# Products of a zero matrix ahead of 17 waits of TensorE, in a five-part block on one core

**Profile.** How to read it: one execution, slowest core, us unless ns; L and a number is a source line. 1 busy time by engine, 2 the same in 40 slices (tenths; PEclk the granted TensorE clock), 3 DMA queues, 4 the chain that set the end, 5 groups by cost and what they waited for, 6 DMA issues and landing times.

```text
span 5183.1 us, 52394 instructions
## 1 busy us (share of the span) xinstructions
PE 4011.8 (77%) x17422; PEld 1999.5 (39%) x17452; DVE 4052.1 (78%) x5964; ACT 2380.5 (46%) x4341; POOL 1569.0 (30%) x1035
## 2 busy tenths in 40 slices
PE   3455788878888888887888888787888888787777
PEld 2122434434343434334343434434343443434243
DVE  5486878879787888879798887978788887977522
ACT  1333454544545454444544454454545445453322
POOL 0142424323242423324142332324142332414100
PEclk9677889989988998989898999999999899988776
DMA  1475666667676676767667676766667576766400
GB/s 53 122 168 138 159 157 146 157 148 168 161 165 151 156 160 140 173 150 171 151 148 167 145 163 155 168 149 163 156 154 158 141 169 161 169 151 154 99 21 27
DMA packets 241427, 753.30 MB, mean 145 GB/s; under 512 B 37650, under 2 KB 132659, under 8 KB 171524
## 3 DMA queue, kind: packets, MB, share of 16 engines
q1 hardware_dynamic: 241156, 749.95, 62.4%
HBM read 647.30 MB, written 101.71 MB: 145 GB/s over the span
## 4 chain that ended last, share of the span: by engine, by line
PE 34%; DVE 32%; ACT 11%; issue 9%; DMA 6%; POOL 5%; SPq 2%; another core or an unknown queue 0%; DVEq 0%; ACTq 0%; POOLq 0%
DVE state L1402 8%; DVE u L1397 6%; PE m L959 5%; POOL state L595 5%; DVE mt L1490 4%; DMA state<-dtx_scratch 4%; PE m L933 4%; PE m L970 4%; PE pd L1134 3%; ACT shared L835 2%; PE y L1013 2%; PE pu L1111 2%; DVE front L1224 2%; SPq L451 2%; DVE front L1339 2%
## 5 line engine op out<-in xcount | busy, mean ns | idle before, releaser
L595 POOL TENSOR_TENSOR state<-state,bc 128x1024 f32<-128x1024 f32 x512 | 1205.1, 2355 | 2073.8 <-DVE u L1397 2073.8
L1402 DVE TENSOR_TENSOR_SCAN state<-decay,u 128x1024 f32<-128x1024 f32 x512 | 1168.1, 2281 | 39.5 <-ACT decay L765 29.7
L933 PE MATMUL m<-w_gu,hats_m 128*128 128x480 f32 (+1 forms) x1536 | 691.5, 591 | 96.3 <-DVE front L1315 91.6
L765 ACT ACTIVATE decay<-decay,a_neg 128x511 f32<-128x511 f32 x1024 | 682.8, 714 | 48.3 <-DMA decay<-dt_scratch 48.2
L1397 DVE TENSOR_TENSOR u<-state,bc 128x1024 f32<-128x1024 f32 x512 | 648.7, 1267 | 38.3 <-DMA state<-dtx_scratch 33.9
L1013 PE MATMUL y<-state,sel 128*32 128x512 f32 x2048 | 299.4, 659 | 285.0 <-POOL state L595 284.8
L959 PE MATMUL m<-w_dn,front 128*128 128x256 f32 (+1 forms) x1536 | 439.5, 433 | 70.2 <-ACT front L701 70.2
L933 PEld LDWEIGHTS m<-w_gu,hats_m 128*128 128x128 f32 x1536 | 288.3, 198 | 443.8 <-issue 253.0
L959 PEld LDWEIGHTS m<-w_dn,front 128*128 128x128 f32 (+1 forms) x1536 | 304.3, 210 | 196.1 <-ACT front L701 102.3
L970 PE MATMUL m<-hats_m,w_in 128*128 128x512 f32 x512 | 301.6, 722 | 34.6 <-DVE front L1356 14.9
L682 ACT ACTIVATE front<-m 128x240 f32<-128x240 f32 (+1 forms) x384 | 139.4, 363 | 399.8 <-PE m L933 377.7
(11 more groups left out here) (253 smaller groups left out, 7100.9 us busy)
## 6 DMA issues: line engine op xcount, KB each, us to landing
decay<-dt_scratch SPq DMA_DIRECT2D x256, 1024.0 KB, 7.2
state<-dtx_scratch SPq DMA_DIRECT2D x256, 1024.0 KB, 11.4
qk_scratch<-shared SPq DMA_DIRECT2D x64, 384.0 KB, 3.0
shared<-qk_scratch SPq DMA_DIRECT2D x384, 64.0 KB
kh<-qk_scratch SPq DMA_DIRECT2D x384, 64.0 KB
xs_scratch<-front SPq DMA_DIRECT2D x16, 1024.0 KB, 6.0
dt_scratch<-front SPq DMA_DIRECT2D x256, 64.0 KB, 1.9
dtx_scratch<-hats_m SPq DMA_DIRECT2D x256, 64.0 KB, 1.7
```

The source lines that it names most:

```text
L595: eng.tensor_tensor(st, st, bc[:, 1:2, :].to_broadcast([P, WIDE, L]), ALU.mult).then_inc(scan_pool.sem, scan_pool.step(f"c{r}{h}"))
L765: ins = eng.activation(d, d, ACT.Exp, scale=a_neg[:, g:g + 1])
L933: mm = eng.matmul(f.bank(f"gu{t}{p}")[:, 0:2 * width], f.norm.hat_t[:, k, t * P:(t + 1) * P], w_gu[:, k, 2 * lo:2 * (lo + width)], start=( ...
L1402: eng.tensor_tensor_scan(st, decay[:, n % ND, h * WIDE * L:(h + 1) * WIDE * L], u[:, :], 0.0, ALU.mult, ALU.add).then_inc(scan_dve.sem, sc ...
```

**Starting point.**

| what | value |
|---|---|
| median of 3 runs | 5173.97 us (5161.23 to 5183.81) |
| profiled execution, its own time | 5184.91 us |
| its span | 5183.1 us |
| TensorE matmul busy | 4011.8 us (77%), 17422 instructions |
| VectorE busy | 4052.1 us (78%) |
| ScalarE busy | 2380.5 us (46%) |
| GpSimd busy | 1569.0 us (30%) |
| mean granted TensorE clock | 0.886 |

**Computes.**

```python
def reference(...):
    x = x + 0.5 * _L0_ffn_ref(_layernorm(x), w_gate, w_up, w_down)
    x = x + _L0_attn_ref(_layernorm(x), W_in, conv_w, conv_b, W_x, W_dt, b_dt, A_log, D, W_out)
    x = x + 0.5 * _L0_ffn_ref(_layernorm(x), w_gate, w_up, w_down)
    x = x + 0.5 * _L1_ffn_ref(_layernorm(x), base_w, base_b, lora_A, lora_B, router_w, router_b)
    x = x + _L1_attn_ref(_layernorm(x), Wq, bq, Wk, bk, Wv, bv, Wo, bo)
    x = x + 0.5 * _L1_ffn_ref(_layernorm(x), base_w, base_b, lora_A, lora_B, router_w, router_b)
    return x

# the scan of _L0_attn_ref
def step(h, inputs):
    dt_t, x_t, B_t, C_t = inputs
    h = jnp.exp(dt_t[..., None] * A) * h + (dt_t * x_t)[..., None] * B_t[:, None, :]
    y = jnp.einsum('bds,bs->bd', h, C_t)
    return (h, y)
```

**Modification.** A matrix of zeros is made, and at 17 named places TensorE multiplies it into a bank that it has open for sums of its own, which adds zero to them. A product has 128 x 128 zeros as its weights and 512 columns of bf16, with `start=False`, so it changes no value. `keep` gives them only while `Y` (between the opening product and the fourth sum) or else `PD` (in attention, between values or transposed sums) is open; with neither open it gives none. The dictionary `KEEP` says how many; all other places that call `keep` get none. All 17 together are 77 products a sequence at most. Every call stands ahead of the wait of its place. The planned order and all else stay.

```diff
+        zero16 = sb("zero16", [P, P], BF16)
...
+        KEEP = {"a": 1, "back gu22": 5, "e230": 5, "lora0 x": 10, "s012": 3, "s122": 3, "s131": 3, "s230": 21, "sum1": 2, "sum10": 3,
+                "sum11": 3, "sum12": 2, "sum2": 2, "sum3": 5, "sum6": 2, "sum7": 3, "sum9": 4}
...
+            eng.memset(zero16[:, :], 0.0)
...
+            mine = {"y": False, "pd": False}
+
+            def keep(site):
+
+                bank = Y if mine["y"] else PD if mine["pd"] else None
+                for _ in range(KEEP.get(site, 0) if bank is not None else 0):
+                    eng.matmul(bank[:, :].rearrange("p (o l) -> p o l", o=L // P), zero16[:, :],
+                               minus16[:, :].rearrange("p (o l) -> p o l", o=1).to_broadcast([P, L // P, P]),
+                               start=False, stop=False, skip_group_check=True)
...
             def ffn(front, r, q, n):
+                own = "front" if front else "back"
...
+                        keep(f"{own} gu{t}{p}")
                         free(f"gu{t}{p}")
...
                         eng.matmul(Y[:, :], diag[:, c, :], skip[:, c, :], start=True, stop=False, skip_group_check=True
                                    ).then_inc(scan_pe.sem, scan_pe.step(f"skip{c}"))
+                        mine["y"] = True
+                    keep(f"sum{r}")
+                    mine["y"] = r % Q != Q - 1
                     eng.wait_ge(scan_pool.sem, scan_pool.after(i, f"c{r}{PARTS - 1}"))
...
             def lora(i, r, q):
+                own = f"lora{r % 2}"
                 yield 8
+                keep(f"{own} x")
                 eng.wait_ge(nr.act.sem, nr.act.after(q, f"hat{T - 1}"))
...
                     width = (t + 1) * P if w == "s" else L - t * P
+                    keep(event)
                     free(event)
...
                 def values(j, t):
-
+                    keep(f"p{j}{t}")
+                    mine["pd"] = False
...
+                    mine["pd"] = t < T - 1
 
                 def transpose_sums(j):
+                    keep(f"ot{j}")
...
+                    mine["pd"] = True
...
                         if k == 0 and g == 0:
+                            mine["pd"] = True
                             eng.wait_ge(att_dve.sem, att_dve.after(r, f"v{T - 1}"))
...
                 yield 99
+                keep("a")
                 eng.wait_ge(att_dve.sem, att_dve.after(r, f"att{J - 1}"))
```

More of the change, by code:

```diff
@@ L944, in ffn @@
                         if part == "a":
+                            keep(f"{own} ht{t}")
                             eng.wait_ge(f.pool.sem, f.pool.after(r, f"rescaled{t}"))
@@ L955, in ffn @@
                     yield 36 + TILE_US * t
+                    keep(f"{own} dn{t}")
                     eng.wait_ge(f.act.sem, f.act.after(r, f"ht{t}b"))
@@ L964, in head @@
                 yield 10
+                keep("head x")
                 eng.wait_ge(nm.act.sem, nm.act.after(WORK.index(("head", i)), f"hat{T - 1}"))
@@ L974, in head @@
                     yield 12 + 4 * m
+                    keep(f"in{m}")
                     if m == 0:
@@ L980, in head @@
                 yield 31
+                keep("pj")
                 eng.wait_ge(head_dve.sem, head_dve.after(i, f"silu{C - 1}"))
@@ L986, in head @@
                     yield 34 + 2.8 * c
+                    keep(f"dt{c}")
                     if c == 0:
@@ L994, in head @@
                     yield 48.6 + 2 * m
+                    keep(f"in{C + m}")
                     eng.wait_ge(head_dve.sem, head_dve.after(i, f"dt{m + 2}" if m < 2 else f"siluz{m - 2}"))
@@ L1001, in scan @@
                     c, slot = r // Q, (ROUNDS * i + r) % NU
+                    if r % Q == 0:
+                        keep(f"skip{c}")
                     if r % Q == 0:
@@ L1017, in scan @@
                     yield ROUND_AT(ROUNDS) + (7, 8, 12, 13)[t]
+                    keep(f"out{t}")
                     if t == 0:
@@ L1031, in lora @@
                 yield 10
+                keep(f"{own} logits")
                 eng.wait_ge(lora_act.sem, lora_act.after(r, "x1"))
@@ L1038, in lora @@
                 yield 15
+                keep(f"{own} gm")
                 eng.wait_ge(lora_dve.sem, lora_dve.after(r, "gm"))
@@ L1045, in lora @@
                     if t == 0:
+                        keep(f"{own} o")
                         eng.wait_ge(lora_act.sem, lora_act.after(r, "gm"))
@@ L1055, in attention @@
                 yield 8
+                keep("att x")
                 eng.wait_ge(nr.act.sem, nr.act.after(q, f"hat{T - 1}"))
@@ L1059, in attention @@
                     yield 10 + 2 * n
+                    keep(f"qk{n}")
                     if n == 0:
@@ L1070, in attention @@
                         yield 10.8 + 2 * n + 0.8 * w
+                        keep(f"{name}{n}")
                         eng.wait_ge(att_act.sem, att_act.after(r, f"{('one', 'two')[w]}{n}"))
@@ L1075, in attention @@
                     yield 18 + t
+                    keep(f"v{t}")
                     if t == 1:
@@ L1118, in maxima @@
                 def maxima(j):
+                    keep(f"m{j}")
                     eng.wait_ge(att_dve.sem, att_dve.after(r, f"md{j}"))
@@ L1166, in attention @@
                     yield 101 + t
+                    mine["pd"] = False
+                    keep(f"o{t}")
                     eng.wait_ge(att_act.sem, att_act.after(r, "a1"))
```

**After the run.** About level: a run takes 0.43% less time than it did.

| | before | changed |
|---|---|---|
| median | 5174.66 us (5161.23 to 5195.01, 8 runs) | 5153.02 us (5141.80 to 5163.76, 8 runs) |
| ratio to before | | 0.9957, 95% interval 0.9939 to 0.9976 |
| span of the profiled execution | 5183.1 us | 5148.7 us |
| mean granted clock | 0.886 | 0.908 |
| half-clock time in all, 2 x (1 - clock) x span | 1182 us | 947 us |

What follows compares the result with a forecast made beforehand. It took TensorE and VectorE as the bounds, with 34% and 32% of the chain of waits. A gain of 2 to 4 us a step, times 16, took 30 to 65 us off 5174: 5125 us, 8 in 10 within 5045 to 5205.

Steps and rivals of the forecast that it cites:

- products fit into the waits: Of 17 us of added TensorE products a step, 12 to 14 us were taken as hidden in its waits.
- 3 to 4 us a step run past the waits: On TensorE, 3 to 4 us of the 17 us of added products a step were taken as overshoot.
- two or three of the half-clock stretches go: On TensorE, two or three of about eight half-clock stretches a step go, saving 6 to 9 us a step.
- about half of the net gain reaches the end: About half the TensorE gain lies where VectorE or the scan bounds the work, leaving 2 to 4 us a step.
- the 4 us net: TensorE's gain a step: 6 to 9 us from half-clock stretches removed, less overshoot of 3 to 4 us.
- The rival, products holding back scores: Products running into ended waits delay scores VectorE awaits; 4 us a step lost, about 5235 us; slower by over 0.5%: 0.17.

Runs made afterwards that it cites:

- e230: Five products of 512 columns a step ahead of these attention scores only, against the kernel before: ratio 0.9987 (0.9974 to 1.0000).

**Why the prediction was partly wrong.**

The forecast was 5125 us, 50 off; measured were 22 off, a ratio of 0.9957 (0.9939 to 0.9976). The time lay within the range and on the forecast's side, the size was less than half.

**The main cause of what was measured:** the products keep some half-clock stretches from coming where VectorE waits for TensorE, and this saves 27 us in the 11 steady steps of the profiles (3243.0 us against 3270.0). About 19 of the 27 lie at stretches that the changed kernel no longer has: five behind e230 at 2.0 us each, and among the state sums one of 3.6 us and two of 2.8 us. (Places are named after the attention scores or the scan's sum whose wait they precede: s230 and e230 are scores of group 2, tile 3, before and after the row maxima; sum1 to sum3 are rounds of the scan.) By medians, 5 products a step ahead of e230 gave a ratio of 0.9987, the 51 at the places other than s230 and e230 gave 0.9972, and both together 0.9962. The largest fill, 21 products ahead of s230, by itself made the kernel slower, 1.0026 (1.0015 to 1.0036), and leaving it out of the change left the time where it was, 0.9962 against 0.9957.

Nineteen products a step at five places (e230, one in the feed-forward part, sum1 to sum3) gave 0.9951, the 58 at the other twelve places 0.9993, though these left less half-clock time (1024 against 1084 us). This pair does not show that only the five places matter: in the profiles the steady steps of both are equally short, and the kernel with the twelve, which has s230's products, loses 12 us against the kernel before from the scan's last rounds to the end.

**That products fit into the waits: right.** A product lets the next start after 0.216 us (median in the changed kernel), 77 are 16.6 us a step, and TensorE's three largest waits fell by 172 us over the run. The Trainium skill, "TensorE: Matmul & The Clock Gate", section "Wait — 56ns, not 53.3ns?", gives 215.7 ns for 512 columns at full clock; the trace agrees.

**That 3 to 4 us a step run past the waits: wrong.** Of 270 groups of products, 262 leave TensorE idle for 0.09 us or more behind them. The overshoot that costs comes twice in the run: in the last two of the 16 attentions, when the other threads of work are running out, the wait ahead of s230 is gone, and its 21 products hold the scores back by 4.5 us (from 4877.63 and from 5103.29 us, in the kernel with these products alone). That is 8 of the 10 us that this kernel takes longer than the kernel before from the scan's last rounds to the end (347.2 us against 336.8).

**That two or three of the half-clock stretches go, worth 6 to 9 us of TensorE a step: right.** There were 7.8 stretches a step and are 5.7. Half-clock time fell from 48.7 to 35.1 us a step in steps 3 to 13, 13.6 us, which is 6.8 us at full clock.

**That about half of the net gain reaches the end: this term failed.** I took one share for all stretches. With no overshoot to take off in the steady steps, 6.8 us a step were freed and 22 us / 16 = 1.4 us arrived, a fifth. The sum had a slip too: half of the 4 us net is 2 us a step, 32 us in all, while the forecast of 50 us takes 3.1 us a step.

The share is a matter of the place. Behind e230 VectorE waits for TensorE's transposed sums, 2.89 us at half clock and 1.01 us at full clock, and there nearly all of the 1.9 us stays; but that stretch comes only in some steps, 5 of 11 in the kernel before. Among the state sums a stretch of 6.8 us, 3.4 us of TensorE's work, costs 2 to 5 us. Behind s230 nothing stays: the scores at half clock keep VectorE waiting 0.83 us more, and with the products there the stretch comes some 7 us later in 5 of 11 steps and adds 1.6 us to another wait of VectorE's, so 3.7 us a step less of half-clock time changed VectorE's order by 0.04 us. Plain delays show the same: 3.0 us of products put behind the wait of s230 and 3.0 us behind that of e230 took the ratio from 0.9957 to 1.0054, 50 us or 3.1 us a step, and of the two the one behind e230 made VectorE's order 2.2 us longer, the other 1.3 us. Most of the half-clock time that the change took away lay where VectorE hardly waited for it.

The Trainium skill, "TensorE: Matmul & The Clock Gate", section "Terms", prices the penalty as throttled time x (1 - K/N), half of the time at half clock. For this change that is an estimate of 118 us (half of 1182 - 947); the runs show 22 us. As a price of TensorE's own time it may stand, but here TensorE sets the pace only in places.

**The rival, products holding back scores, 5235 us:** did not come in the steady steps, but with the products ahead of s230 alone (5183.34 us) the same effect shows in the last two attentions.

**What stays open.** The products ahead of s230 cost 13 us alone and nothing within the change. In the profiles the changed kernel is 8 us shorter over the steady steps than the one without s230, and 6 us longer at the end; that is one profile of each, and why the steady steps should gain was not found. How the gain divides among the state sums and the other small fills was not tried one by one, and intervals of 0.3% are too wide for it. Of the 27 us of the steady steps about 8 are not put down to a place. The counts of stretches per step come from one profile of each kernel.

**What to carry to other kernels.**

Before filling a wait of TensorE to hold its clock, look for the engine that waits for TensorE in the microseconds behind it: a stretch at half clock costs what that engine then waits, not half of its length. Look also at where the stretch goes, since one that is driven from a cheap place can come back at a dearer one. A fixed number of filling products is right only while the wait is there; look at the last steps, where the overlap that made the wait is missing. And a higher mean clock is no measure of success: the kernels with products at s230 and e230 alone (1.0014) and at s230 alone (1.0026) had one too.

**What the runs showed of the hardware.**

Whether a half-clock stretch comes at a place depends on little: 5 products ahead of e230, 1.25 us in a wait of 1.72 us, took the stretch of 10.2 us there from 14 of 44 steps (four kernels without these products) to none of 55 (five kernels with them), and with products of 128 columns it came in none of 11 steps. In the kernel before the same work can go either way: in two steps with that stretch and three without it, TensorE's waits in the 8 us ahead of e230's scores were the same within 0.01 us in place and length (0.29, 0.27, 0.21 and 1.72 us). In the steady steps the stretches have lengths of 3.4, 6.8, 10.2 or 13.7 us, and the steady steps of one kernel differ by up to 7 us (293.8 to 300.4 us in the kernel before, between first multiplications of the scan) as stretches come or don't. The spread of the times, 0.8% over 30 runs of the kernel before, 5152.58 to 5194.51 us, is larger than any effect measured here.
